# Folded query weights for two groups of the second layer, clips on GpSimd, gates spread by a matmul

## The chip, the cores and the metric

One Trainium2 chip, 8 cores. Each core runs the whole program on one element of the batch; the cores exchange nothing. The time is that of the slowest core, in microseconds on the device.

## The reference, cut to what matters

```python
x = x + tanh(g_xattn[0]) * xattn0(layernorm(x), ctx)      # with rope on the queries
x = x + tanh(g_ffn[0])   * ffn0(layernorm(x))             # ternary weights, activations in 8 bits
x = x + tanh(g_xattn[1]) * xattn1(layernorm(x), ctx)      # no rope on the queries
x = x + tanh(g_ffn[1])   * ffn1(x)                        # f16 activations
# xattn1, for each of 16 heads h (S=112 rows, D=512, K=128, Q=384, R=64, D_C=128, L=375):
q_hk  = x @ Wq.T                # 112 x 128 of a head
q_big = q_hk @ w_kc_q           # 112 x 384
q_r   = q_big @ W_qr            # 112 x 64
k_r   = kv_rope @ W_kr          # 375 x 64
attn  = softmax(q_r @ k_r.T)
ctx_c = attn @ kv_rope          # 112 x 128
out   = sum over h of (ctx_c @ w_kc_kv) @ Wo.T
```

## The kernel before, in words

Each layer's 16 heads are worked in 4 groups of 4 (`HG`, `GROUPS`); group numbers G run from 0 to 3 in layer 0 and 4 to 7 in layer 1. Rows of x lie on 112 partitions. Every engine has its own program, written out by hand in the order in which it runs, and the engines meet at semaphores. Some of a wait's count is a group's number.

Layer 0, for a group: `qh` (queries, 16 f32 matmuls), `qb` (12), rope products on VectorE (`rope_of`) and their sums on GpSimd (`rope_sums`), `qr_`, `qd_` (queries in the space of the context, 4 matmuls), then `step(G)`: four heads of `scores` (3 f16 matmuls on high and low halves), each followed by the maximum and the normalising on VectorE and the exponential on ScalarE, then `turn` (transposes of the probabilities), `pv`, `lat_` and `out_`. `step(G)` also places the next group's queries and the last group's output between the heads, as work for TensorE while a softmax runs.

In layer 1 there is no rope, so the kernel folds w_kc_q, W_qr and W_kr into one 128x128 matrix a head beforehand: `wt` and `v_` (in a group: 12 and 4 matmuls), copied to `v_of(G)` by ScalarE. Then `qh(G)` gives the queries and `qd_(G)` multiplies them by that matrix. `qh(4)` and `qd_(4)` stand alone between the norm and `step(4)`; the heads of `qh(5)` stand around and in `step(4)`. `keep_warm` issues matmuls that nobody reads.

The feed-forward weights of layer 0 come in 8 chunks of two halves, index i from 0 to 15 (i below 8: up, the others: down). For each half: the sum of absolute values (`absolute`, twelve on ScalarE, four on VectorE), after eight of them the mean's inverse (`sum_abs`, `total`, `inverse`), rounding to int32 (`round_`, ScalarE) and a clip to -1..1 in bf16 (`ternary`, VectorE). Lists handed to `step` on ScalarE and VectorE (`extra`) say which of these run at which place of a step; `more(k)` runs the k-th list.

The feed-forward layer of layer 0 is quantised. VectorE makes the moments; GpSimd takes a power (`f0_pow`, L1335) that VectorE needs for the scale at L1230; L1232 makes the quantised input. Up matmuls (L725), bias, gelu, squares, a second power on GpSimd (`hpow`, L1341), four quarters of `hq` (L1273), their transposes (L738) and `down` (L685) in two column parts. b2 is scaled on GpSimd (L1332) and added to x there (L1339).

SP issues all loads in one queue, in the order of its program, each behind the wait that frees its buffer (`load_wq` and so on, L285 to L320). Loads that nobody waits for yet stand in the same queue as those wanted at once. The gates are loaded by L340, two values broadcast to 128 partitions, twice.

```python
for n, g in (("g_xattn", 0), ("g_ffn", 2)):
    sp.dma_start(gates[:, g:g + 2], w[n].to_broadcast([P, 2])).then_inc(gates_in, 16)
```

## Time and profile before

| | us |
|---|---|
| three runs | 229.68, 230.5, 219.25 |
| their median | 229.68 |
| the profiled execution | 218.88 |
| its span, slowest core (core 4) | 217.1 |
| spans of the other cores | 212.3 to 215.5 |

| engine | busy us | share |
|---|---|---|
| TensorE matmul | 194.9 | 90% |
| VectorE | 124.2 | 57% |
| ScalarE | 120.2 | 55% |
| GpSimd | 15.7 | 7% |

How to read it: PE is TensorE's matmuls, PEld its weight loads, DVE VectorE, ACT ScalarE, POOL GpSimd, SP the queue that issues the loads. All times are microseconds from the span's start, unless ns. An f32 matmul shows as two records, an f16 or bf16 one as one. A row's "idle before" is what the engine waited, with the engine and line that released it. L numbers are lines of the kernel before; the clock is the granted one, 1.00 for 2.4 GHz and 0.50 for 1.2 GHz.

### The profile page before, as it was taken

To read this page: it belongs to the slowest core of one execution; us is meant where nothing else is said; L and a number is where in the kernel's file an instruction comes from. 1 tells how busy PE (TensorE), PEld (TensorE's weight loads), DVE (VectorE), ACT (ScalarE), POOL (GpSimd) and SP (SyncE) were. 2 spreads that over 40 slices of the span, in tenths; PEclk is the share of its full clock that TensorE was granted. 3 is DMA by queue.
4 is the path that set the end of the run, shared out by engine and by line. 5 is a ranking of instruction groups with operands and counts; after the bars stand their busy time and mean duration, and the time that the engine had idled before them with its cause. 6 is when DMAs were issued, how large, how long until landed. Compare 5 with 4: busy or idle time off the path is not lost.

```text
span 217.1 us, 3777 instructions; the slowest of 8 cores (212.3 to 217.1 us)
## 1 busy us (share of the span) xinstructions
PE 194.9 (90%) x1518; PEld 156.7 (72%) x1518; DVE 124.2 (57%) x282; ACT 120.2 (55%) x239; POOL 15.7 (7%) x23
## 2 busy tenths in 40 slices
PE   8498999749999998599879788999999999998994
PEld 7397897738678773376647668986878876767983
DVE  1109383326324967845786855077987886926603
ACT  2010357963379558665946671258777597563810
POOL 1005004000400040001120100000000000000000
PEclk9759999996999999889979999999999999999999
DMA  4999999499999999939999979998602405010001
GB/s 96 247 339 320 326 347 317 153 336 336 318 352 342 325 343 352 363 95 246 282 340 279 328 257 326 319 326 349 242 0 62 183 0 196 8 34 0 3 3 42
DMA packets 10416, 49.54 MB, mean 228 GB/s; under 512 B 1552, under 2 KB 2160, under 8 KB 6432
## 3 DMA queue, kind: packets, MB, share of 16 engines
q1 hardware_dynamic: 10400, 49.31, 69.5%
q8 instruction: 12, 0.20, 0.3%
q14 instruction: 4, 0.03, 0.1%
HBM read 49.08 MB, written 0.23 MB: 227 GB/s over the span
## 4 chain that ended last, share of the span: by engine, by line
PE 35%; issue 31%; DMA 16%; DVE 9%; SPq 3%; ACT 3%; POOL 1%; POOLq 0%; DVEq 0%
DMA kcq<-in_kcq 13%; PE ps L590 5%; PE ps L429 4%; DMA wq<-in_wq 4%; PE ps L444 3%; PE ps L780 3%; PE ps L768 3%; PE ps L725 2%; PE ps L559 2%; PE ps L544 2%; PE ps L487 2%; SPq L340 2%; PE ps L473 2%; PE ps L576 1%; DVE stat L1252 1%
## 5 line engine op out<-in xcount | busy, mean ns | idle before, releaser
L429 PE MATMUL ps<-xnT,wq 128*128 128x112 f32 x256 | 34.6, 290 | 3.7 <-DMA wq<-in_wq 3.3
L429 PEld LDWEIGHTS ps<-xnT,wq 128*128 128x128 f32 x256 | 33.2, 205 | 5.0 <-DMA wq<-in_wq 3.9
L590 PE MATMUL ps<-wo,lat 128*112 128x384 f32 (+2 forms) x104 | 31.4, 434 | 0.2 <-ACT lat L803 0.2
L796 ACT ACTIVATE prob<-ps,mxn 112x375 f32<-112x375 f32 x32 | 18.2, 570 | 17.4 <-DVE mxn L1058 17.3
L1058 DVE TENSOR_REDUCE mxn<-ps 112x1 f32<-112x375 f32 x32 | 17.2, 546 | 17.0 <-PE ps L535 16.6
L535 PE MATMUL ps<-kvT,qd 128*112 128x375 f16 x96 | 20.8, 328 | 1.8 <-ACT prob L796 1.6
L590 PEld LDWEIGHTS ps<-wo,lat 128*112 128x112 f32 x104 | 15.9, 178 | 8.6 <-issue 2.4
L675 PE MATMUL ps<-ones 128*128 128x128 f32 x144 | 19.8, 297 | 1.0 <-POOL half_neg L1323 1.0
L1031 DVE SCALAR_TENSOR_TENSOR ffn<-ffn 128x512 f16<-128x512 f32 x32 | 20.2, 685 | 0.4
L675 PEld LDWEIGHTS ps<-ones 128*128 128x128 f32 x144 | 18.8, 211 | 1.3 <-POOL half_neg L1323 1.0
L1072 DVE TENSOR_TENSOR roped<-ps,ropeq 128x448 f32<-128x448 f32 (+1 forms) x30 | 13.7, 523 | 9.0 <-PE ps L457 8.8
L859 ACT ACTIVATE ffn<-ffn,stat 128x1024 int32<-128x1024 f32 x16 | 17.7, 1140 | 0.0
L832 ACT ACTIVATE probT<-ps 125x448 f16<-125x448 f32 (+1 forms) x24 | 11.3, 541 | 10.1 <-PE ps L544 10.1
L535 PEld LDWEIGHTS ps<-kvT,qd 128*112 128x112 f16 x96 | 11.1, 131 | 7.7 <-ACT prob L796 4.7
L1031 DVE SCALAR_TENSOR_TENSOR qd<-ps,qd 128x448 f16<-128x448 f32 x8 | 5.0, 624 | 20.1 <-ACT qd L817 20.1
L868 ACT ACTIVATE ffn<-ffn 128x1024 f16<-128x1024 f32 x16 | 16.0, 1049 | 0.0
L1319 POOL TENSOR_TENSOR roped<-roped 128x448 f32<-128x448 f32 (+1 forms) x10 | 9.9, 1013 | 62.9 <-DVE roped L1072 62.9
L1065 DVE TENSOR_SCALAR prob<-prob,rinv 112x375 f32<-112x375 f32 x32 | 13.3, 416 | 1.1
L444 PE MATMUL ps<-qhk,kcq 128*128 128x112 f32 x72 | 10.6, 309 | 3.3 <-DMA kcq<-in_kcq 3.1
L444 PEld LDWEIGHTS ps<-qhk,kcq 128*128 128x128 f32 x72 | 10.1, 221 | 4.2 <-DMA kcq<-in_kcq 3.4
L544 PEld LDWEIGHTS ps<-ident,prob 112*125 112x125 f32 x96 | 11.4, 191 | 1.9 <-DVE prob L1065 1.0
L842 ACT ACTIVATE ffn<-ffn 128x1024 bf16<-128x1024 f32 x12 | 12.5, 1046 | 0.0
(135 smaller groups left out, 277.0 us busy)
## 6 DMA issues: line engine op xcount, KB each, us to landing
ffn<-in_ffn SPq DMA_DIRECT2D x16, 1024.0 KB, 16.4
wo<-in_wo SPq DMA_DIRECT2D x8, 1024.0 KB, 13.0
wq<-in_wq SPq DMA_DIRECT2D x7, 1024.0 KB, 10.5
kcq<-in_kcq SPq DMA_DIRECT2D x8, 768.0 KB, 15.0
qrkr<-in_qrkr SPq DMA_DIRECT2D x4, 640.0 KB, 22.1
kckv<-in_kckv SPq DMA_DIRECT2D x8, 256.0 KB, 13.7
qrkr<-in_qrkr SPq DMA_DIRECT2D x4, 512.0 KB, 8.0
wq<-in_wq SPq DMA_DIRECT2D x4, 256.0 KB, 8.1
```

The costliest lines, as they stand in the source:

```text
L429: last = nc.tensor.matmul(ps[:, qh_bank(G, h), h * S:(h + 1) * S], wq[:, G % 2, h, c], xnT[:, c], start=(c == 0), stop=(c == DK - 1))
L444: last = nc.tensor.matmul(ps[:, QBB + j, h * S:(h + 1) * S], kcq[:, G % 2, at:at + P], qhk[:, h], start=True, stop=True)
L535: last = nc.tensor.matmul(ps[0:S, SC[h % 2], 0:L], qd16[:, i, at:at + S], kvT16[:, k], start=(t == 0), stop=(t == 2))
L544: last = nc.tensor.transpose(ps[0:LP, TRB[c], h * S:(h + 1) * S], prob[0:S, h, c * LP:(c + 1) * LP], ident[0:S, 0:S])
L590: last = nc.tensor.matmul(ps[0:S, bank, cols], lat[:, G % 2, h], wo[:, G % 2, h, cols], start=(first and h == 0), stop=(final and h == HG ...
L675: nc.tensor.matmul(ps[:, bank, 0:P], ones[:, :], ones[:, :], start=True, stop=True)
L796: nc.scalar.activation(prob[0:S, h, :], ps[0:S, SC[h % 2], 0:L], ACT.Exp, bias=mxn[0:S, h:h + 1], accum_out=rsum[0:S, h:h + 1]).then_inc(e ...
L859: nc.scalar.activation(whole(n)[:, half], raw(n)[:, half], ACT.Copy, scale=winv[:, g:g + 1]).then_inc(rounded, 1)
L868: nc.scalar.activation(ffn16[:, n, 0, half], raw(n)[:, half], ACT.Copy, scale=W_SCALE).then_inc(f1_high, 1)
L1031: return nc.vector.scalar_tensor_tensor(dst, src, scale, high, ALU.mult, ALU.subtract)
L1058: nc.vector.tensor_reduce(mxn[0:S, h:h + 1], ps[0:S, SC[h % 2], 0:L], AX_X, ALU.max, negate=True).then_inc(max_done, 1)
L1072: last = nc.vector.tensor_tensor(roped[:, dst, cols].rearrange("p (h s) -> p h s", h=count), ps[:, QBB + j if bank is None else bank, cols ...
```

## The change

1. Groups 4 and 5 (`FOLDED`) no longer make queries. Their weights Wq come in another layout, and `fold` multiplies each head's by its key matrix: 4 f32 matmuls of 128x128x128 a head, eight heads (k from 0 to 7). ScalarE takes the result times 16 as an f16 high half (`take_fold`), VectorE the low half (`fold_lows`), both into wq's own space. `qd_folded` multiplies high and low halves of the normed x by them, 48 f16 matmuls a group, in place of `qh` and `qd_`. The head k=0 to 4 are folded in the feed-forward layer, k=5 ahead of step 4, 6 and 7 in step 4. Their PSUM banks are `FOLDB`: fold 4 uses bank 6, which `down` writes next.
2. The clips run on GpSimd, behind and between its other work. Roundings 12 to 15 move from ScalarE to VectorE. Five absolutes stay on ScalarE, eleven run on VectorE, at other places of the steps.
3. The gates are loaded as one row and spread to 128 partitions by a matmul with ones, early; tanh reads them from PSUM.
4. Loads: ffn chunks of layer 0 are issued later, kcq(6) and qrkr(6) ahead of wq(4), and b2 behind b1.
5. In layer 0's last step `wt(4)`, `v_(4)` and part of `out_(2)` stand earlier; fewer warm-ups in the feed-forward layer.

```diff
-ABS_ON_ACT = 12
+ROUNDED_ON_ACT, ABS_ON_ACT = 12, (0, 2, 4, 6, 14)
...
+FOLD_SCALE = 16.0
+FOLDED = (GROUPS, GROUPS + 1)
...
-WARM_START, WARM_ROPE, WARM_GELU, WARM_NORM = 10, 3, 14, 11
+WARM_START, WARM_ROPE, WARM_GELU, WARM_NORM = 10, 3, 12, 11
...
+        FOLDB = (2, 7, 4, 5, 6, 4, 7, 4)
...
+                if G - 2 in FOLDED:
+                    sp.wait_ge(qd_done, G - 1)
+                elif G >= 2:
...
+            for n, g in (("g_xattn", 0), ("g_ffn", 2)):
+                sp.dma_start(gates_row[:, g:g + 2], w[n]).then_inc(gates_in, 16)
             load_wq(1)
             load_kcq(1)
             load_kckv(0)
             load_qrkr(1)
-            load_ffn(0, 0, 3)
+            load_ffn(0, 0, 1)
             load_wq(2)
-            load_ffn(0, 3, 4)
-            for n, g in (("g_xattn", 0), ("g_ffn", 2)):
-                sp.dma_start(gates[:, g:g + 2], w[n].to_broadcast([P, 2])).then_inc(gates_in, 16)
+            load_ffn(0, 1, 3)
             load_kcq(2)
             load_wo(0)
...
+            load_ffn(0, 3, 4)
...
+            load_kcq(6)
+            load_qrkr(6)
             load_wq(4)
-            load_kcq(6)
-            sp.wait_ge(rope_mul, QK * GROUPS)
-            sp.dma_start(b2[0:S], w["b2"].to_broadcast([S, D])).then_inc(b2_in, 16)
-            load_qrkr(6)
             sp.wait_ge(terned, 2 * 2)
             for i in range(2):
                 sp.dma_start(b1[i][0:S], w["b1"][:, i * F // 2:(i + 1) * F // 2]
                              .to_broadcast([S, F // 2])).then_inc(b1_in, 16)
+            sp.wait_ge(rope_mul, QK * GROUPS)
+            sp.dma_start(b2[0:S], w["b2"].to_broadcast([S, D])).then_inc(b2_in, 16)
...
+            def fold(k):
+                G, h = fold_of(k)
+                if h == 0:
+                    pe.wait_ge(wq_in[G % 2], 16 * ((G + G % 2) // 2))
+                    pe.wait_ge(v_out, G + 1 - GROUPS)
+                if k == 1:
+                    pe.wait_ge(first_added, 1)
+                if FOLDB[k] in FOLDB[:k]:
+                    pe.wait_ge(fold_low, k - FOLDB[:k][::-1].index(FOLDB[k]))
+                if k == HG + 1:
+                    pe.wait_ge(v_out, GROUPS)
+                for c in range(DK):
+                    last = nc.tensor.matmul(ps[:, FOLDB[k], c * DC:(c + 1) * DC],
+                                            wqk[:, G % 2, h, c * P:(c + 1) * P],
+                                            v_of(G)[:, h % 2, h // 2], start=True, stop=True)
+                last.then_inc(fold_done, 1)
+            def qd_folded(G):
+                for h in range(HG):
+                    pe.wait_ge(fold_low, HG * (G - GROUPS) + h + 1)
+                    for t, (i, k) in enumerate(((0, 0), (1, 0), (0, 1))):
+                        for c in range(DK):
+                            if G == GROUPS and h == 0 and c % 2 == 0:
+                                if t == 0:
+                                    pe.wait_ge(xn_high, c // 2 + 1)
+                                if t == 2:
+                                    pe.wait_ge(xn_low, c // 2 + 1)
+                            last = nc.tensor.matmul(ps[:, QDB, h * S:(h + 1) * S],
+                                                    wq16[:, G % 2, h, i, c], xn16[:, k, c],
+                                                    start=(t == 0 and c == 0),
+                                                    stop=(t == 2 and c == DK - 1))
+                last.then_inc(qd_done, 1)
...
+                if G == GROUPS:
+                    fold(6)
                 qh(n, gap0)
                 if before and not queries:
                     out_(G - 1, (0,))
                 scores(G, 1)
+                if G == GROUPS:
+                    fold(7)
                 qh(n, gap1)
                 if before and not queries:
                     out_(G - 1, (1,))
                 scores(G, 2)
                 if queries and before and ly == 0:
...
                 if queries and before and ly == 0:
                     qb(n, 0)
+                if last_of_0:
+                    wt(GROUPS)
                 scores(G, 3)
-                if last_of_0:
-                    total(1)
...
-                    wt(GROUPS)
+                    out_(G - 1, (2,))
+                    v_(GROUPS)
                 if G in (GROUPS, 2 * GROUPS - 1):
                     keep_warm(WARM_SOFTMAX[G == GROUPS], lat_bank(G))
                 turn(G)
-                if G == 1:
-                    total(0)
+                if last_of_0:
+                    total(1)
                 if before and queries:
                     out_(G - 1, (1,))
-                if last_of_0:
-                    v_(GROUPS)
                 pv(G)
                 if last_of_0:
                     wt(GROUPS + 1)
                 if queries and ly == 0:
                     qr_(n)
-                if last_of_0:
-                    out_(G - 1, (2,))
                 if ly == 0:
                     lat_(G)
                 if last_of_0:
                     out_(G - 1, (3,))
-                if queries:
+                if queries and n in FOLDED:
+                    qd_folded(n)
+                elif queries:
                     qd_(n)
+                if G == 1:
+                    total(0)
...
+            pe.wait_ge(gates_in, 32)
+            nc.tensor.matmul(ps[:, QHB, 0:4], ones[0:1, :], gates_row[:, :], start=True,
+                             stop=True).then_inc(gates_spread, 1)
...
             wt(GROUPS + 2)
+            fold(0)
+            fold(1)
...
+            pe.wait_ge(fold_low, 2)
             wt(GROUPS + 3)
-            keep_warm(WARM_GELU, DOWN[0][0])
-            v_(GROUPS + 3)
-            keep_warm(WARM_GELU // 2, DOWN[0][0])
+            fold(2)
+            fold(3)
+            keep_warm(WARM_GELU, FOLDB[4])
+            fold(4)
...
+                if i == 1:
+                    pe.wait_ge(fold_low, 5)
+                    pe.wait_ge(wt_out, GROUPS)
                 down(DOWN[0], i - 1)
+            v_(GROUPS + 3)
...
-            qh(GROUPS, (0, 1, 2, 3))
-            qh(GROUPS + 1, (0,))
-            qd_(GROUPS)
-            qh(GROUPS + 1, (1,))
+            qd_folded(GROUPS)
+            fold(5)
...
-            step(3, spread(round_, 6, 1, 1, 0, 2, 2))
...
+            step(3, [[], [], [(absolute, 14)], [(round_, 7)], [(round_, 9), (round_, 10), (round_, 11)],
+                     [(round_, 8)]])
...
-            norm_out(1, xnT[:, :, :])
-            take_qh(GROUPS)
+            for i in range(2):
+                act.wait_ge(n_turned, 2 + i + 1)
+                nc.scalar.activation(xn16[:, 0, 2 * i:2 * i + 2].rearrange("p c s -> p (c s)"),
+                                     ps[:, NORMB[i], 0:2 * S], ACT.Copy).then_inc(xn_high, 1)
+            act.wait_ge(xn_low, 1)
+            nc.scalar.activation(xnT[:, 0:2].rearrange("p c s -> p (c s)"),
+                                 ps[:, NORMB[0], 0:2 * S], ACT.Copy).then_inc(xn_copied, 1)
             take_qd(GROUPS)
+            take_fold(5)
             for G in range(GROUPS, 2 * GROUPS - 1):
-                step(G, spread(w_high, 4 * (G - GROUPS), 0, 0, 0, 2, 2))
+                places = spread(w_high, 4 * (G - GROUPS), 0, 0, 0, 2, 2)
+                if G == GROUPS:
+                    places[1].append((take_fold, 6))
+                    places[2].append((take_fold, 7))
+                step(G, places)
...
+            def fold_lows(k):
+                G, h = fold_of(k)
+                dve.wait_ge(fold_high, k + 1)
+                low_half(wq16[:, G % 2, h, 1].rearrange("p c k -> p (c k)"), ps[:, FOLDB[k], :],
+                         wq16[:, G % 2, h, 0].rearrange("p c k -> p (c k)"),
+                         FOLD_SCALE).then_inc(fold_low, 1)
...
-            step(3, [[(absolute, 15)], [(sum_abs, 1)], [(inverse, 1)], [(ternary, 5)],
-                     [(ternary, 6), (ternary, 7), (ternary, 8), (ternary, 9), (add_first, 0),
-                      (ternary, 10)], []])
...
+            step(3, [[], [], [(absolute, 15), (sum_abs, 1)], [(inverse, 1)],
+                     [(round_, 12), (round_, 13), (round_, 14), (round_, 15), (add_first, 0)], []])
...
-            ternary(15)
+            fold_lows(3)
+            fold_lows(4)
...
             qd_low(GROUPS)
+            fold_lows(5)
...
-                step(G, [[], [], lows[0:2] if G > GROUPS else [], [], lows[2:5], lows[5:8]]
+                step(G, [[(fold_lows, 6)] if G == GROUPS else [], [(fold_lows, 7)] if G == GROUPS else [],
...
-            for G in range(1, GROUPS):
-                rope_sums(G)
+            def clip(lo, hi):
+                for i in range(lo, hi):
+                    n, half, _ = weights_of(i)
+                    if i < ROUNDED_ON_ACT:
+                        pool.wait_ge(rounded, i + 1)
+                    else:
+                        pool.wait_ge(dve_rounded, i + 1 - ROUNDED_ON_ACT)
+                    if i >= 4:
+                        pool.wait_ge(terned, i - 3)
+                    nc.gpsimd.tensor_scalar(tern(n)[:, half], whole(n)[:, half], 1.0, -1.0, ALU.min,
+                                            ALU.max).then_inc(terned, 1)
+            rope_sums(1)
+            rope_sums(2)
+            clip(0, 3)
+            rope_sums(3)
+            clip(3, 8)
             pool.wait_ge(b2_in, 16)
             pool.wait_ge(gates_done, 1)
             nc.gpsimd.tensor_scalar(b2[0:S], b2[0:S], gates[0:S, 2:3], 1.0, ALU.mult,
                                     ALU.mult).then_inc(b2_gated, 1)
+            clip(8, 11)
             pool.wait_ge(f0_var, 1)
             nc.gpsimd.tensor_tensor(DD, VE, half_neg[0:S, 0:1], ALU.pow).then_inc(f0_pow, 1)
+            clip(11, 13)
             pool.wait_ge(xq_made, 1)
             pool.wait_ge(b2_gated, 1)
             nc.gpsimd.tensor_tensor(x[0:S, :], x[0:S, :], b2[0:S], ALU.add).then_inc(xb_made, 1)
+            clip(13, 16)
```

GpSimd's queue in layer 0's end and the feed-forward layer, before, from the last rope sum (ropeq holds b2, stat the moments):

```order
L1319 TENSOR_TENSOR roped<-roped 128x448 [waits rope_mul]
L1319 TENSOR_TENSOR roped<-roped 128x448
L1332 TENSOR_SCALAR ropeq<-ropeq,gates 112x512 [waits gates_done,b2_in]
L1335 TENSOR_TENSOR stat<-stat,half_neg 112x1 [waits f0_var]
L1339 TENSOR_TENSOR x<-x,ropeq 112x512 [waits f0_b2_gated,f0_xq]
L1341 TENSOR_TENSOR stat<-stat,half_neg 112x2 [waits f0_hvar]
```

and now, from the last of the clips 4 to 7:

```order
L1452 TENSOR_SCALAR ffn<-ffn 128x1024 [waits terned,w_rounded] x4
L1462 TENSOR_SCALAR ropeq<-ropeq,gates 112x512 [waits gates_done,b2_in]
L1452 TENSOR_SCALAR ffn<-ffn 128x1024 [waits terned,w_rounded] x3
L1466 TENSOR_TENSOR stat<-stat,half_neg 112x1 [waits f0_var]
L1452 TENSOR_SCALAR ffn<-ffn 128x1024 [waits terned,w_rounded]
L1452 TENSOR_SCALAR ffn<-ffn 128x1024 [waits terned,w_rounded_on_vector]
L1471 TENSOR_TENSOR x<-x,ropeq 112x512 [waits f0_b2_gated,f0_xq]
L1452 TENSOR_SCALAR ffn<-ffn 128x1024 [waits terned,w_rounded_on_vector] x3
L1474 TENSOR_TENSOR stat<-stat,half_neg 112x2 [waits f0_hvar]
```

Eight clips (ffn<-ffn) now stand between b2's scaling and the second power, three of them ahead of the first.

VectorE's queue where the quarters of hq are made (ffn<-roped), before:

```order
L1269 TENSOR_SCALAR roped<-roped,stat 112x512
L1273 TENSOR_SCALAR ffn<-roped 112x512 [waits dve_chain]
L1273 TENSOR_SCALAR ffn<-roped 112x512 [waits f0_odd_quarters_scaled]
L1269 TENSOR_SCALAR roped<-roped,stat 112x512
L1273 TENSOR_SCALAR ffn<-roped 112x512 [waits dve_chain]
L1273 TENSOR_SCALAR ffn<-roped 112x512 [waits f0_odd_quarters_scaled]
L1117 TENSOR_SCALAR ffn<-ffn 128x1024 [waits w_rounded]
L1276 RECIPROCAL stat<-stat 112x1
```

and now (wq<-ps,wq are low halves of folds):

```order
L1375 TENSOR_SCALAR roped<-roped,stat 112x512
L1379 TENSOR_SCALAR ffn<-roped 112x512 [waits dve_chain]
L1379 TENSOR_SCALAR ffn<-roped 112x512 [waits f0_odd_quarters_scaled]
L1375 TENSOR_SCALAR roped<-roped,stat 112x512
L1379 TENSOR_SCALAR ffn<-roped 112x512 [waits dve_chain]
L1379 TENSOR_SCALAR ffn<-roped 112x512 [waits f0_odd_quarters_scaled]
L1131 SCALAR_TENSOR_TENSOR wq<-ps,wq 128x512 [waits wq_v_high] x2
L1383 RECIPROCAL stat<-stat 112x1
```

In the place of the last clip there are two low halves, on which the first down matmul waits.

VectorE's queue in step 4, from its first maximum (mxn), before:

```order
L1058 TENSOR_REDUCE mxn<-ps 112x1 [waits sc_done] x2
L1063 RECIPROCAL rinv<-rsum 112x1 [waits exp_done]
L1065 TENSOR_SCALAR prob<-prob,rinv 112x375 [waits recip_done]
L1058 TENSOR_REDUCE mxn<-ps 112x1 [waits sc_done]
L1063 RECIPROCAL rinv<-rsum 112x1 [waits exp_done]
L1065 TENSOR_SCALAR prob<-prob,rinv 112x375 [waits recip_done]
L1058 TENSOR_REDUCE mxn<-ps 112x1 [waits sc_done]
L1063 RECIPROCAL rinv<-rsum 112x1 [waits exp_done]
L1065 TENSOR_SCALAR prob<-prob,rinv 112x375 [waits recip_done]
L1063 RECIPROCAL rinv<-rsum 112x1 [waits exp_done]
L1065 TENSOR_SCALAR prob<-prob,rinv 112x375 [waits recip_done]
L1031 SCALAR_TENSOR_TENSOR probT<-ps,probT 125x448 [waits tr_high] x3
```

and now, from the low half of fold 5:

```order
L1131 SCALAR_TENSOR_TENSOR wq<-ps,wq 128x512 [waits wq_v_high]
L1166 TENSOR_REDUCE mxn<-ps 112x1 [waits sc_done] x2
L1171 RECIPROCAL rinv<-rsum 112x1 [waits exp_done]
L1173 TENSOR_SCALAR prob<-prob,rinv 112x375 [waits recip_done]
L1131 SCALAR_TENSOR_TENSOR wq<-ps,wq 128x512 [waits wq_v_high]
L1166 TENSOR_REDUCE mxn<-ps 112x1 [waits sc_done]
L1171 RECIPROCAL rinv<-rsum 112x1 [waits exp_done]
L1173 TENSOR_SCALAR prob<-prob,rinv 112x375 [waits recip_done]
L1166 TENSOR_REDUCE mxn<-ps 112x1 [waits sc_done]
L1171 RECIPROCAL rinv<-rsum 112x1 [waits exp_done]
L1173 TENSOR_SCALAR prob<-prob,rinv 112x375 [waits recip_done]
L1131 SCALAR_TENSOR_TENSOR wq<-ps,wq 128x512 [waits wq_v_high]
```

Three low halves stand ahead of the first maximum, ahead of the third and ahead of the last normalise.

## Rows read from the trace of the kernel before

**Rows 1.** The page's first line.
```profile
span 217.1 us, 3777 instructions; the slowest of 8 cores (212.3 to 217.1 us)
```

**Rows 2.** The chain that ended last: start us, us, what held it.
```profile
20.57 27.59 DMA kcq<-in_kcq
```

**Rows 3.** Windows: stretch, each engine's busy us, granted clock, DMA share, GB/s.
```profile
core 4: us, PE busy (x) PEld busy (x) DVE busy (x) ACT busy (x) POOL busy (x), PEclk, DMA share, GB/s
36.00:46.00 10.00, 7.98 (x79) 7.05 (x75) 3.02 (x8) 8.19 (x18) 0.00 (x0) 1.00 0.62 216
48.00:90.00 42.00, 38.81 (x261) 28.33 (x261) 25.24 (x55) 26.36 (x52) 4.83 (x4) 0.96 1.01 341
98.00:107.00 9.00, 9.00 (x76) 6.25 (x74) 5.26 (x10) 6.67 (x10) 0.69 (x1) 1.00 1.02 248
49.60:53.00 3.40, 3.40 (x18) 3.40 (x17) 2.37 (x8) 1.70 (x4) 0.00 (x0) 0.50 0.97 335
90.60:94.00 3.40, 3.40 (x28) 3.05 (x29) 0.71 (x4) 0.28 (x1) 0.00 (x0) 0.50 0.45 188
```

**Rows 4.** TensorE's timeline: start us, us, group, idle time before it and its releaser.
```profile
39.88 1.15 PE L429 MATMUL ps<-xnT,wq 128*128 128x112 f32 x8 [1.13 <-DMA wq<-in_wq]
...
48.20 1.15 PE L444 MATMUL ps<-qhk,kcq 128*128 128x112 f32 x8 [3.09 <-DMA kcq<-in_kcq]
```

**Rows 5.** Tile ffn on VectorE: instructions and ns of one.
```profile
L1093 DVE TENSOR_REDUCE stat<-ffn x4: 1210/1211/1214, 77.2 to 87.0; 128x1 f32<-128x1024 f32 x4
```

**Rows 6.** SP's timeline at wq(4), and the DMA view of that window.
```profile
83.56 0.43 SPq L288 DMA_DIRECT2D wq<-in_wq  x1
...
wq<-in_wq SPq DMA_DIRECT2D x1, 1024.0 KB, 10.5
```

**Rows 7.** GpSimd's timeline, and its two-input additions by shape.
```profile
101.34 0.69 POOL L1332 TENSOR_SCALAR ropeq<-ropeq,gates 112x512 f32<-112x512 f32 x1 [23.02 <-DMA ropeq<-in_b]
...
107.27 0.72 POOL L1335 TENSOR_TENSOR stat<-stat,half_neg 112x1 f32<-112x1 f32 x1 [5.24 <-DVE stat L1222]
...
122.57 1.08 POOL L1341 TENSOR_TENSOR stat<-stat,half_neg 112x2 f32<-112x2 f32 x1 [11.36 <-DVE stat L1257]
...
L1319 POOL TENSOR_TENSOR roped<-roped 128x448 f32<-128x448 f32 x6 | 7.1, 1196 | 50.4 <-DVE roped L1072 50.4
```

**Rows 8.** VectorE's timeline, feed-forward layer of layer 0.
```profile
108.72 0.16 DVE L1230 SCALAR_TENSOR_TENSOR stat<-stat 112x1 f32<-112x1 f32 x1
...
109.44 0.43 DVE L1232 TENSOR_SCALAR xn<-roped 112x512 bf16<-112x512 f32 x1
...
126.81 0.43 DVE L1273 TENSOR_SCALAR ffn<-roped 112x512 bf16<-112x512 f32 x1 [0.43 <-ACT roped L970]
```

**Rows 9.** TensorE's timeline there: warm-ups, transposes, first down matmuls.
```profile
117.67 3.39 PE L675 MATMUL ps<-ones 128*128 128x128 f32 x28
...
125.13 0.76 PE L738 MATMUL ps<-identb,ffn 112*128 112x112 bf16 x8 [1.20 <-DVE ffn L1273]
...
126.13 0.86 PE L685 MATMUL ps<-ffn 128*112 128x384 bf16 x4 [0.24 <-ACT ffn L975]
```

**Rows 10.** Groups by line and shape: busy us, mean ns of one.
```profile
L1031 DVE SCALAR_TENSOR_TENSOR ffn<-ffn 128x512 f16<-128x512 f32 x32 | 20.2, 685 | 0.4
...
L768 PE MATMUL ps<-probT,ffn 128*128 128x112 f16 x128 | 6.5, 213 | 0.3 <-ACT probT L791 0.3
```

**Rows 11.** Timelines of ScalarE, VectorE and TensorE, head of layer 1.
```profile
134.01 0.36 ACT L791 ACTIVATE xnT<-ps 128x224 f32<-128x224 f32 x1 [3.32 <-PE ps L407]
...
141.84 1.03 DVE L1058 TENSOR_REDUCE mxn<-ps 112x1 f32<-112x375 f32 x2 [0.46 <-PE ps L535]
...
146.80 1.56 PE L544 MATMUL ps<-ident,prob 112*125 112x112 f32 x12 [0.18 <-DVE prob L1065]
...
150.04 1.04 PE L520 MATMUL ps<-qhk,v_sb 128*128 128x112 f32 x8
...
151.41 1.12 PE L576 MATMUL ps<-ctxT,kckv 128*128 128x112 f32 x8 [0.32 <-ACT ctxT L900]
```

154 lines of the change are left out of this document (96 added, 58 removed).

## The prediction

> **What bounds the kernel now.** I read the page first, then the chain that ended last, then the windows and each engine's timeline where the chain changes hands. The span is 217.1 us of the profiled execution's 218.88, so 1.8 us lie around it [rows 1]. Against that execution I sum; it stands at the fastest of the three runs shown (219.25) and 4.7% under their median of 229.68, so my number is one for an undisturbed run.
>
> Layer 0's first half is bound by the weight stream. The chain has 27.59 us until kcq(2) lands, which is queued right behind the two gates broadcasts [rows 2]. The windows say why: from 36 to 46 us the queues moved 216 GB/s, from 48 to 90 us 341 GB/s [rows 3]. So the two broadcasts cost 10 x (341 - 216) = 1250 KB of stream, 1250 / 341 = 3.7 us. TensorE pays for it with idle times of 1.13 us (wq(2)) and 3.09 us (kcq(2)) [rows 4], and after the second its granted clock is 0.50, the 1.2 GHz level, from 49.6 to 53.0: 3.4 us at half speed lose 1.7 us. From there to 85 us TensorE is the bound; then softmax, which waits for VectorE, then TensorE again to 105 us. The feed-forward layer is a chain of short steps on VectorE, ScalarE and GpSimd with TensorE between them. Layer 1's attention is bound by TensorE from 152 us on; only its first step (141.8 to 146.8) is a softmax with warm-up matmuls beside it.
>
> **The change part by part.**
>
> A, layer 0. The gates come as two small loads, spread by one matmul: the 3.7 us return to the stream. ffn chunks are queued later, so kcq(2) lands 6 to 7 us earlier than at 48.2 while TensorE wants it 1.1 us earlier. TensorE gains 1.1 + 3.1 + 1.7 = 5.9 us by the third step. Seven absolutes go from ScalarE to VectorE (1.21 us each [rows 5]), sixteen clips leave VectorE, four roundings join it. In step 3 no absolute stands between the maxima any more, and wt(4) is made beside the softmax, not behind it, so the half-clock stretch 90.6 to 94.0 [rows 3] and some 3.2 us of waiting can go: up to 4.9 us more, 10.8 in all. What comes next decides what that is worth.
>
> B, GpSimd takes the clips, and its queue is strictly in order: b2's scaling, clips 8 to 10, then the power that the quantised input waits for. b2's load now stands behind kcq(6), qrkr(6), wq(4) and b1. In before wq(4) is issued at 83.56 and lands 10.5 us later, at 94.1 [rows 6]. Take off 3.7; kcq(6) and qrkr(6), 1311 KB, now stand ahead of it, 3.8 us at 341 GB/s: 94.2. b1 and b2, 1147 KB, come behind; the stretch in which before loads them runs at 248 GB/s [rows 3]: 4.6 us, so b2 lands at 98.8. GpSimd: scaling 0.69 for 512 columns (it took 23.02 us of waiting for b2 even in before) [rows 7]. A clip has 1024 columns: twice 0.69 is 1.38, less an instruction's fixed part; I take 1.3. Ends: 1.2, and 2.5 if it goes like the two-input additions (1.196 us for 448 columns). Three clips 3.9, the power 0.72: done at 98.8 + 0.7 + 3.9 + 0.7 = 104.1. From there VectorE needs 109.44 + 0.43 - 108.72 = 1.15 to the quantised input [rows 8]: 105.3 with the semaphores, against 109.87. **Gain 4.6 us**, not 5.9 or 10.8: even with only 5.9 TensorE's side is ready first. Later clips are done in time: 11 and 12, the addition (twice a clip at most) and 13 to 15 end near 113, and the second power, at 122.57 in before [rows 7], is wanted at 117.9.
>
> The Trainium skill (GPSIMD Engine Reference, section 3.1) reports 769 ns for 512 elements at 1.8 cycles each; the row of this trace has 694 ns. By the page's rate a clip would take about 1.54 us, an estimate, and the input would be ready 0.7 us later.
>
> C, folds in the feed-forward layer. A fold is four f32 matmuls 128x128x128; fourteen such warm-ups take 3.39 us [rows 9], so 0.97 each. Folds 0 and 1 fill 1.9 us ahead of the quantised input, 2 to 4 take the place of warm-ups: nothing on the path. Their high copies and the low halves 0 to 2 replace roundings and clips of like size. Low halves 3 and 4 don't hide: they stand behind VectorE's last hq quarter (126.81 + 0.43 = 127.24), 2 x 0.685 [rows 8, 10], end at 128.6 in before's time, and down's first chunk, which used to start at 126.13 [rows 9], now waits for both, since down's bank is fold 4's. **Cost 2.5 us.** Down itself takes the 3.7 us it took (v(7) comes in, the waits inside go). Lower end 2.0, upper 3.0.
>
> D, the clock there. In before TensorE idled 1.20 us ahead of the transposes [rows 9]; now from the end of fold 4 to down, some 5 us, it has two batches of four transposes. The idle time of 3.09 us was followed by 3.4 us at 0.50 [rows 3, 4]. A whole such stretch over down costs 1.7; part of it may fall into the idle time: I take **+1.2**, ends 0 and 1.7. The up matmuls started low before and will again: 0, ends -1.7 and +1.5.
>
> E, the head of layer 1. Same start, transposes done at 134.0. Two copies of 0.36 and two low halves of 0.39 let 48 f16 matmuls at 6.45/128 = 0.050 us [rows 10] run to 137.0; copy and low half of qd, with fold 5 (0.97) on TensorE meanwhile, put the first maximum at 138.7, where it stood at 141.84 [rows 11]: 3.1 us gained. Then three low halves stand between the maxima on VectorE. The fifth goes ahead of the first maximum: 139.5. The sixth waits for ScalarE's copy behind exp 1 and holds the third maximum back by 1.0. The seventh waits for the copy behind exp 3 (about 0.6) and adds 0.7 ahead of the last normalise: 1.3. The old way from first maximum to turn is 146.80 - 141.84 = 5.0; the new turn starts at 139.5 + 5.0 + 1.0 + 1.3 = 146.8. **The 3.1 us are all given back.** Behind pv, from 150.04, 48 matmuls (2.4 us) stand where four f32 ones stood and the next matmul began at 151.41: **+1.0 us** on a stretch bound by TensorE. Ends -1.0 and +1.5.
>
> F, the clock in that step: six warm-ups end 3.3 us before the turn, where 0.18 us were idle [rows 11]. **+0.6**, ends 0 and 1.7.
>
> The Trainium skill (TensorE: Matmul & The Clock Gate, Part 1) has the low clock as the default, which sustained activity releases; by that both idle stretches would cost near 1.7 and the sum would be 1.6 us higher. This trace has the fall behind 3.09 us and none behind 1.20.
>
> Sum: 217.1 - 4.6 + 2.5 + 1.2 + 1.0 + 0.6 = 217.8, plus 1.8: **219.6 us**, no change.
>
> **Rivals.**
> R1, faster: b2 lands early or clips hide, and TensorE's whole 10.8 us arrive: 217.8 - 6.2 = 211.6, so 213.4 us. For it: where the stream ends is my estimate over five loads, and clips 0 to 7 have 20 us of idle GpSimd. Against: b2 must land by 92.6, and 23 us of waiting for it stand in before.
> R2, slower: int32 input and bf16 output make a clip on GpSimd 3 us, more than twice my row. Then the first power ends at 109.2 and the input is 5.1 us later than I have it; clips 11 to 15, the addition behind them, end at 125.5, 2.5 us after the second power is wanted (123.0). 219.6 + 5.1 + 2.5 = 227.2 us. The trace has no int32 operation on GpSimd, only the 1.196 us row speaks for it. It decides from 2.4 us a clip, where the time passes 223.
> R3: the folding gives what its matmul count says (layer 1 loses 40 f32 matmuls, at the 0.9 us that four of them took from 150.04 [rows 11] 9 us, and gets 96 of 0.050 and three folds, 7.7), because clock and low halves stay hidden: 219.6 - 1.8 - 1.0 = 216.8 us.
>
> **Chances.** Forecast 0.42, R3 0.15, R1 0.28, R2 0.15. A measurement here can tell about 2% (4.4 us) from no change. Forecast and R3 lie within it but for their edges; so faster 0.31, same 0.53, slower 0.16. Range: R1's 213.4 to the costs' upper ends (D, F +1.6, clips at 2.5 us +3.6, E +0.5) 225.5.
>
> **What would show it.** Right: GpSimd waits for b2 until 98 to 100 and VectorE idles before the scaling by DD; down's first chunk starts behind two low halves of wq; TensorE has a 3 us gap before layer 1's first turn. Step B is wrong if f0_pow runs at once behind f0_var; R2 if a clip takes over 2.4 us; A if kcq(2) is still waited for; E if the turn comes within 11 us of the transposes.

## The result, and the profile after

The changed kernel is slower: 229.75 us (229.03 to 230.02) beside 218.76 and 219.25 us for the kernel before on the same chip; the ratio is 1.0485, 95% interval 1.0439 to 1.0531. 219.6 us (213.4 to 225.5) had been forecast. Its profiled execution has a span of 227.7 us where before had 217.1 [rows 1]. In two of the three batches of experiments some cores of nearly every run were held at a lower clock than the rest; a whole run's time is given below only where none was held, and "cores" is the median over the dies whose four cores all stayed above 0.92. The three batches ran on three chips, each with the kernel before beside it: e1 to e4, then e5 to e7 and c1, then e8, e9, c2 and c3. The changed kernel itself was timed only with the result, so a time of an experiment beside its 229.75 us compares two chips.

The GpSimd timeline of the changed kernel (start, length, instruction, in brackets the idle time before it and what ended it) has the largest part of the loss in one row:

```profile
90.18 1.36 POOL L1452 TENSOR_SCALAR ffn<-ffn 128x1024 bf16<-128x1024 int32 x1 [8.65 <-ACT ffn L946]
104.58 0.70 POOL L1462 TENSOR_SCALAR ropeq<-ropeq,gates 112x512 f32<-112x512 f32 x1 [13.03 <-DMA ropeq<-in_b]
105.23 3.05 POOL L1452 TENSOR_SCALAR ffn<-ffn 128x1024 bf16<-128x1024 int32 x3
108.24 0.56 POOL L1466 TENSOR_TENSOR stat<-stat,half_neg 112x1 f32<-112x1 f32 x1
```

GpSimd stands for 13.03 us at b2's scaling, runs the three clips that had come due in the meantime, and only then makes the power (L1466). In before the power stood ready behind the scaling and waited 5.24 us for VectorE [rows 7]; now VectorE waits for the power, as its timeline says:

```profile
108.91 0.92 DVE L1337 SCALAR_TENSOR_TENSOR stat<-stat 112x1 f32<-112x1 f32 x1 [8.85 <-POOL stat L1466]
109.86 1.24 DVE L1338 TENSOR_SCALAR roped<-roped,stat 112x512 f32<-112x512 f32 x1
111.14 0.43 DVE L1339 TENSOR_SCALAR xn<-roped 112x512 bf16<-112x512 f32 x1
...
127.85 0.43 DVE L1379 TENSOR_SCALAR ffn<-roped 112x512 bf16<-112x512 f32 x1 [0.44 <-ACT roped L1060]
128.19 1.28 DVE L1131 SCALAR_TENSOR_TENSOR wq<-ps,wq 128x512 f16<-128x512 f32 x2
```

The last row is low halves 3 and 4. On TensorE (rows that answer to [rows 9, 11]):

```profile
111.62 0.56 PE L790 MATMUL ps<-identb,xn 112*128 112x112 bf16 x4 [10.58 <-DVE xn L1339]
...
129.53 1.53 PE L752 MATMUL ps<-ffn 128*112 128x384 bf16 x4 [2.60 <-DVE wq L1131]
...
140.03 0.60 PE L431 MATMUL ps<-ident,xn 112*128 112x112 f32 x4 [0.36 <-DVE xn L1126]
...
153.10 2.86 PE L609 MATMUL ps<-ident,prob 112*125 112x112 f32 x12 [3.05 <-DVE prob L1173]
155.75 2.45 PE L626 MATMUL ps<-probT,kvn 125*128 125x448 f16 x6
```

Three idle times, 10.58, 2.60 and 3.05 us, and the windows show what the clock did around each (columns: window, length, busy time and instructions of the five engines, granted clock, DMA share, GB/s):

```profile
104.60:111.60 7.00, 0.00 (x0) 0.00 (x0) 2.62 (x4) 0.00 (x0) 6.22 (x7) 0.50 0.96 317
111.60:115.00 3.40, 3.38 (x17) 2.23 (x18) 1.81 (x5) 1.14 (x2) 3.35 (x4) 0.52 0.91 317
115.00:128.40 13.40, 10.44 (x93) 8.51 (x91) 10.27 (x24) 9.90 (x24) 1.64 (x2) 1.00 0.74 262
128.40:135.30 6.90, 5.77 (x28) 3.98 (x28) 1.42 (x4) 1.09 (x2) 0.00 (x0) 0.51 0.54 169
135.30:152.40 17.10, 14.03 (x145) 12.29 (x142) 9.67 (x24) 7.62 (x17) 0.54 (x1) 1.00 0.81 230
152.40:159.20 6.80, 6.10 (x22) 4.07 (x23) 4.17 (x9) 3.52 (x5) 0.00 (x0) 0.50 0.55 195
```

On this core, core 2, down and the first turn with its PV run at 1.2 GHz, for 6.9 and 6.8 us, not 3.4. It is the worst of the eight. On the other seven the low stretch around down lasts 3.4 us; at the turn or in the PV behind it five have one of 3.4 us, and cores 6 and 7 have none, behind the same idle time of 3.05 us. Core 0 around down, then core 6 at its turn and PV:

```profile
128.50:131.90 3.40, 3.39 (x17) 2.43 (x18) 0.30 (x2) 0.54 (x1) 0.00 (x0) 0.51 0.59 195
154.80:158.20 3.40, 3.37 (x24) 2.17 (x25) 1.93 (x4) 2.64 (x5) 0.00 (x0) 1.00 0.77 263
154.83 1.56 PE L609 MATMUL ps<-ident,prob 112*125 112x112 f32 x12 [3.05 <-DVE prob L1173]
```

A single core is a poor yardstick here: the profiled core of before was its slowest (217.1 us, the eight have a median of 213.4). So I read the same points of all eight cores' timelines. The table has the median (us) over the cores that were not held (all eight, but four of e2, two of e4, and six of e5, e6, e7 and c1) of: x complete (the start of L1120 of the changed kernel, the last moments of the residual); from there to xq (end of L1339); to the first up matmul; to the first down matmul; down, until its last matmul ends; to the transposes of layer 1's norm; to the first turn; to the first scores of group 5; to the end; and the span. Columns of medians don't add up exactly, and x differs from batch to batch as well as from kernel to kernel.

| kernel | x | to xq | to up | to down | down | to transposes | to turn | to scores | to end | span |
|---|---|---|---|---|---|---|---|---|---|---|
| before | 103.5 | 3.08 | 1.06 | 15.18 | 4.58 | 2.86 | 13.23 | 5.56 | 64.7 | 213.4 |
| changed | 98.0 | 14.66 | 1.69 | 17.33 | 6.54 | 2.87 | 13.07 | 8.08 | 65.2 | 226.6 |
| e1_b2_early | 97.8 | 4.22 | 2.01 | 15.52 | 6.54 | 2.87 | 13.07 | 8.08 | 65.2 | 214.6 |
| e2_pow_first | 96.8 | 4.22 | 1.05 | 15.62 | 6.73 | 2.87 | 13.07 | 8.64 | 65.1 | 214.9 |
| e8_clips_behind | 99.4 | 3.08 | 1.64 | 15.77 | 6.51 | 2.87 | 13.07 | 8.08 | 65.1 | 215.9 |
| e3_bank | 97.0 | 13.40 | 1.70 | 15.61 | 4.93 | 2.87 | 13.07 | 8.07 | 65.2 | 220.5 |
| e9_warm_down | 100.5 | 11.14 | 1.70 | 16.91 | 4.88 | 2.87 | 13.07 | 9.29 | 65.2 | 225.8 |
| e4_warm_turn | 96.8 | 13.37 | 1.69 | 17.50 | 6.48 | 2.87 | 13.07 | 6.55 | 65.2 | 223.6 |
| e5_lows_late | 97.1 | 13.11 | 1.70 | 17.21 | 6.49 | 2.87 | 10.99 | 6.55 | 65.3 | 221.6 |
| e7_before_gates | 103.4 | 3.08 | 1.06 | 13.52 | 5.30 | 2.85 | 13.23 | 5.57 | 64.7 | 213.6 |
| e6_b2_early_no_fold | 97.3 | 4.22 | 1.06 | 14.83 | 4.58 | 2.85 | 13.24 | 5.56 | 64.7 | 207.7 |
| c1_all | 98.3 | 4.22 | 2.48 | 13.81 | 4.93 | 2.87 | 10.99 | 6.55 | 65.3 | 209.3 |
| c2_all_clips_behind | 99.4 | 3.08 | 1.65 | 14.14 | 4.94 | 2.87 | 10.99 | 6.55 | 65.3 | 209.9 |
| c3_no_fold | 98.2 | 3.08 | 1.15 | 14.36 | 4.58 | 2.86 | 13.23 | 5.57 | 64.7 | 208.1 |

The change brings x 5.6 us forward and then loses 11.6 us on the way to xq, 0.6 to up, 2.2 ahead of down, 2.0 in it, 2.5 between turn and scores, and 0.5 later. In the changed kernel and its variants "to xq" hangs on when b2 lands, and moves by up to 3.5 us from batch to batch with the same code; so the experiments are read column by column.

### The profile page after: what moved, and what is told of

The parts are those of the page before. It is cut to its first block, busy times and chain, and to the rows that moved or that the text cites. A ratio compares the mean times of both kernels' runs of the same rounds, so it can differ in the third digit from the quotient of the medians.

```text
span 227.7 us, 3927 instructions; the slowest of 8 cores (224.3 to 227.7 us)
## 1 busy us (share of the span) xinstructions
PE 198.2 (87%) x1582; PEld 158.1 (69%) x1582; DVE 133.5 (59%) x287; ACT 114.4 (50%) x229; POOL 31.5 (14%) x39
## 4 chain that ended last, share of the span: by engine, by line
issue 44%; PE 31%; DVE 13%; POOL 5%; DMA 4%; ACT 1%; SPq 1%; POOLq 0%; DVEq 0%
PE ps L455 6%; DMA wq<-in_wq 4%; POOL ffn L1452 3%; PE ps L859 3%; PE ps L847 3%; DVE roped L1180 2%; PE ps L600 2%; PE ps L752 2%; PE ps L622 2%; PE ps L800 2%; DVE prob L1173 2%; PE ps L470 2%; PE ps L499 1%; PE ps L609 1%; DVE stat L1358 1%
## 5 line engine op out<-in xcount | busy, mean ns | idle before, releaser
L455 PE MATMUL ps<-xnT,wq 128*128 128x112 f32 x192 | 26.7, 294 | 2.3 <-DMA wq<-in_wq 2.0
L455 PEld LDWEIGHTS ps<-xnT,wq 128*128 128x128 f32 x192 | 25.7, 209 | 3.2 <-DMA wq<-in_wq 2.7
L1452 POOL TENSOR_SCALAR ffn<-ffn 128x1024 bf16<-128x1024 int32 x16 | 16.8, 1062 | 23.1 <-ACT ffn L946 23.1
L742 PE MATMUL ps<-ones 128*128 128x128 f32 x126 | 17.5, 300 | 1.0 <-POOL half_neg L1438 1.0
L919 ACT ACTIVATE probT<-ps 125x448 f16<-125x448 f32 (+1 forms) x24 | 11.6, 542 | 11.9 <-PE ps L609 11.9
L742 PEld LDWEIGHTS ps<-ones 128*128 128x128 f32 x126 | 16.7, 214 | 1.1 <-POOL half_neg L1438 1.0
L609 PE MATMUL ps<-ident,prob 112*125 112x112 f32 x96 | 13.5, 296 | 3.3 <-DVE prob L1173 3.2
L609 PEld LDWEIGHTS ps<-ident,prob 112*125 112x125 f32 x96 | 12.3, 206 | 5.5 <-DVE prob L1173 5.4
L1173 DVE TENSOR_SCALAR prob<-prob,rinv 112x375 f32<-112x375 f32 x32 | 14.8, 464 | 1.1
L946 ACT ACTIVATE ffn<-ffn,stat 128x1024 int32<-128x1024 f32 x12 | 13.3, 1144 | 1.1 <-DVEq L1219 1.1
L1429 POOL TENSOR_TENSOR stat<-stat,half_neg 112x1 f32<-112x1 f32 x3 | 1.6, 545 | 87.8 <-DVE stat L1124 87.8
```

Of the source, the lines that this page charges most:

```text
L455: last = nc.tensor.matmul(ps[:, qh_bank(G, h), h * S:(h + 1) * S], wq[:, G % 2, h, c], xnT[:, c], start=(c == 0), stop=(c == DK - 1))
L609: last = nc.tensor.transpose(ps[0:LP, TRB[c], h * S:(h + 1) * S], prob[0:S, h, c * LP:(c + 1) * LP], ident[0:S, 0:S])
L742: nc.tensor.matmul(ps[:, bank, 0:P], ones[:, :], ones[:, :], start=True, stop=True)
L1173: nc.vector.tensor_scalar(prob[0:S, h, :], prob[0:S, h, :], rinv[0:S, h:h + 1], None, ALU.mult).then_inc(prob_done, 1)
L1452: nc.gpsimd.tensor_scalar(tern(n)[:, half], whole(n)[:, half], 1.0, -1.0, ALU.min, ALU.max).then_inc(terned, 1)
```

## The experiments

Each is the changed kernel but for what its diff shows, unless it says otherwise.

**b2 early.** Theory: the wait for b2 at the head of GpSimd's queue holds the quantised input. Rival: the stream is the bound, and the wait only moves.

```diff
             load_wo(3)
+            sp.wait_ge(rope_mul, QK * GROUPS)
+            sp.dma_start(b2[0:S], w["b2"].to_broadcast([S, D])).then_inc(b2_in, 16)
             load_kcq(6)
...
-            sp.wait_ge(rope_mul, QK * GROUPS)
-            sp.dma_start(b2[0:S], w["b2"].to_broadcast([S, D])).then_inc(b2_in, 16)
             load_kcq(7)
```

> The load of b2 is issued ahead of kcq(6), qrkr(6) and wq(4) instead of behind them and b1. Theory 1 (the wait for b2 at the head of GpSimd's queue sets the quantised input): b2 is there before 98, GpSimd's scaling no longer waits 13.03 us, f0_pow ends at about 99.0, right behind f0_var (98.4), and with the two slowed VectorE steps (0.92 and 1.24) xq is there at about 101.6 instead of 111.57: about 218 to 221 us against the changed kernel's 229.75. Rival (the stream is the bound and the wait only moves): kcq(6), qrkr(6), wq(4) and b1 land later by what b2 takes, the two foldings, the up matmuls or the biases wait for them instead, and no more than 3 us are gained, 227 us or above.

Measured: 218.46 us, beside 217.39, 218.58 and 219.7 of the kernel before; cores 214.7 against 213.8. GpSimd of this kernel (core 6), with no wait for b2 and the power right behind f0_var, which ends at 99.16:

```profile
92.13 1.12 POOL L1462 TENSOR_SCALAR ropeq<-ropeq,gates 112x512 f32<-112x512 f32 x1
93.22 1.04 POOL L1452 TENSOR_SCALAR ffn<-ffn 128x1024 bf16<-128x1024 int32 x1
95.13 2.24 POOL L1452 TENSOR_SCALAR ffn<-ffn 128x1024 bf16<-128x1024 int32 x2 [0.87 <-ACT ffn L946]
99.24 0.72 POOL L1466 TENSOR_TENSOR stat<-stat,half_neg 112x1 f32<-112x1 f32 x1 [1.88 <-DVE stat L1329]
```

x to xq falls from 14.66 to 4.22 us. Up to down falls too, from 17.33 to 15.52, although the low halves still hold down: in the changed kernel the up matmuls run at 0.50, in whole or in part, on all eight cores behind the long idle time, and here on none. The rival is right to a small degree: on this core TensorE waits 1.89 us for wq(4) ahead of the first folding, and xq to up is 2.01 us at the median.

**Power first.** The same wait taken away on GpSimd instead of in the loads.

```diff
             clip(3, 8)
-            pool.wait_ge(b2_in, 16)
-            pool.wait_ge(gates_done, 1)
-            nc.gpsimd.tensor_scalar(b2[0:S], b2[0:S], gates[0:S, 2:3], 1.0, ALU.mult,
-                                    ALU.mult).then_inc(b2_gated, 1)
             clip(8, 11)
...
             clip(11, 13)
+            pool.wait_ge(b2_in, 16)
...
```

> All loads as in the changed kernel; on GpSimd the scaling of b2 moves behind f0_pow and two clips, to just ahead of its first use. Theory 1: f0_pow ends at about 99.0 although b2 lands at about 104.6, xq at about 101.6, TensorE's 10.58 us of idle time ahead of the transposes is near 0 to 1, and the time is that of the run with b2 early, 218 to 221 us. Rival (b1, kcq(7) and wq(5) land too late for an earlier start): up starts early but its biases or foldings 2 to 4 wait for b1, kcq(7) or wq(5); 224 us or more. Were the clips beside VectorE the larger part of the delay, xq would stay at 108 or later.

Measured: 219.71 us; cores 215.2 against 213.8. x to xq is 4.22 us again, with b2's scaling at 105.0. Two different cures, one result: the queue's order is the cause, 10.4 us of it. What is left above before's 3.08 is one row of VectorE (core 1):

```profile
100.34 1.30 DVE L1337 SCALAR_TENSOR_TENSOR stat<-stat 112x1 f32<-112x1 f32 x1
```

1.30 us for a step on one column that took 0.16 in before. It ends at 101.64, as clip 12 does on GpSimd (clips 11 and 12 together take 2.04 us from 99.58).

**Clips behind xq.** The kernel with the power first, and clips 11 and 12 wait for xq as well.

```diff
-            clip(11, 13)
             pool.wait_ge(xq_made, 1)
+            clip(11, 13)
```

> The run with f0_pow first, and clips 11 and 12 now wait for the quantised input too, so that no GpSimd clip runs beside VectorE between f0_var and xq. Theory (a clip on GpSimd slows a VectorE step beside it, 1.30 against 0.16 us for L1337): L1337 takes 0.16 again, x to xq takes 3.08 us as in the kernel before instead of 4.22, and the cores' median falls by up to 1.1 us from 214.9 (or by 0.1, where the foldings' wait for wq(4) takes its place: up starts at 103.7 on such a core). Rival (the long L1337 is the wait for f0_pow seen in another way, as the power ends at 99.6): x to xq stays at 4.2.

Measured: ratio to before 0.9999 (0.9958 to 1.0040). x to xq is 3.08 us on every core, and the row on core 5:

```profile
101.75 0.16 DVE L1337 SCALAR_TENSOR_TENSOR stat<-stat 112x1 f32<-112x1 f32 x1
```

The power ends 0.7 us before either row begins, so the 1.30 us were not a wait for it; the clips beside the step had cost 1.14 us. Half of that arrives: xq to up grows from 1.05 to 1.64, since TensorE is still at foldings 0 and 1 when xq is there (core 0: they end at 104.5, xq at 104.1). On that core the granted clock was 0.81 there, and the two foldings took 2.42 us for the 2.05 of the changed kernel, so in part this is the clock of this batch. With GpSimd's order alone put right the changed kernel is as fast as the kernel before, no faster.

**Another bank.** Is it low halves 3 and 4 that hold down?

```diff
-        FOLDB = (2, 7, 4, 5, 6, 4, 7, 4)
+        FOLDB = (2, 7, 4, 5, 4, 4, 7, 4)
...
-                    pe.wait_ge(fold_low, 5)
                     pe.wait_ge(wt_out, GROUPS)
                 down(DOWN[0], i - 1)
+            pe.wait_ge(fold_low, 5)
             v_(GROUPS + 3)
```

(The warm-ups go on writing down's bank, which is no longer FOLDB[4].)

> Folding 4 is made in bank 4 instead of bank 6, so that the first down matmuls do not wait for its low half; v_(GROUPS + 3), behind three quarters of the down matmuls, waits for it instead. Theory (step C: the two low halves behind hq hold the down matmuls): the wait of 2.60 us ahead of down goes to about 0.3, down begins at about 127.2 instead of 129.5, TensorE's clock may stay high through it (then 3.7 us instead of 6.9), and the time falls by 2.3 (clock unchanged) to 5.5 us: 224 to 227.5. Rival (hq itself, 1 us later than before, and the low clock of the up stage are what costs): down begins as early, but ends late for its clock, 227.5; or the wait goes over to v_(GROUPS + 3) and the last quarter, and less than 1 us is gained, 229 or above.

Measured: 224.35 us; cores 220.6. TensorE in it:

```profile
127.81 0.37 PE L815 MATMUL ps<-identb,ffn 112*128 112x112 bf16 x4 [1.09 <-DVE ffn L1379]
128.02 0.82 PE L752 MATMUL ps<-ffn 128*112 128x384 bf16 x4
```

No wait ahead of down, and four matmuls in 0.82 instead of 1.53 us. Up to down is 15.61 instead of 17.33 us, down 4.93 instead of 6.54: 3.3 us together, inside the theory's range; the rest of the difference in time lies ahead of up, where x and b2 came earlier on this chip. This run takes away wait and low clock together.

**Warm down.** It parts them: the wait stays and is filled with warm-up matmuls.

```diff
                 if i == 1:
+                    keep_warm(10, 3)
                     pe.wait_ge(fold_low, 5)
```

> The changed kernel with 10 warm-up matmuls (20 passes, 2.4 us) in TensorE's wait of 2.60 us ahead of the first down matmul; the wait for the low halves itself stays. It parts the two costs of step C and D, the wait and the clock. Theory (D: the clock falls for the idle time in that wait): down starts as late (17.3 us behind up), but takes 4.6 to 4.9 us instead of 6.54; the cores' median falls from 226.5 (changed kernel) or, with the faster granted stretch of this chip, to 223 to 224.5. Rival (the low clock comes from the idle time ahead of up or whatever TensorE does): down stays at 6.5, 225.5 to 226.5.

Measured: ratio 1.0391 (1.0305 to 1.0478), against 1.0485 (1.0439 to 1.0531) for the changed kernel on another chip; the intervals overlap, so the columns have to tell. TensorE (core 6):

```profile
129.31 2.46 PE L742 MATMUL ps<-ones 128*128 128x128 f32 x20
132.08 0.86 PE L752 MATMUL ps<-ffn 128*112 128x384 bf16 x4 [0.31 <-DVE wq L1132]
```

Down takes 4.88 us on all eight cores although it starts nearly as late (16.9 us behind up, not 17.3). Filling the idle time keeps the clock up, and the low clock costs 1.7 us in down; the wait alone, from the run before, about as much. But most of the 1.7 us does not arrive: turn to scores is 9.29 instead of 8.08 us, since on six of the eight cores the low clock from the turn on now lasts 6.8 us, where in the changed kernel it did on one. From xq to the first scores of group 5 the columns fall by 0.9 us in all.

**Warm turn.** The same question at the first turn of layer 1.

```diff
-WARM_SOFTMAX = (10, 6)
+WARM_SOFTMAX = (10, 16)
```

> 16 warm-up matmuls instead of 6 ahead of the turn in the first step of layer 1 (32 passes, about 4 us, over the 3.05 us in which TensorE idles). Theory (step F: the granted clock falls for that idle time): the clock stays at 1.0 from 152 to 160, the turn takes 1.56 instead of 2.86, PV 2.2 instead of 3.8, the folded product about 1.9 instead of 2.58: about 3 us less, 226.8. Rival 1 (the clock falls here whatever TensorE does): durations unchanged, 229.75 or, where the warm-ups run over the end of the wait, up to 1 us more. Rival 2: a wait behind (ctxT or wo) takes the gain, 229.

Measured: 227.29 us; cores 223.4. TensorE (core 0):

```profile
148.16 3.73 PE L742 MATMUL ps<-ones 128*128 128x128 f32 x32
152.71 1.56 PE L609 MATMUL ps<-ident,prob 112*125 112x112 f32 x12 [0.82 <-DVE prob L1173]
154.11 1.35 PE L626 MATMUL ps<-probT,kvn 125*128 125x448 f16 x6
```

Turn, PV and the folded product run at full clock, and turn to scores is 6.55 instead of 8.08 us. That median rests on two cores, and two of eight cores of the changed kernel have 6.55 without the warm-ups. The six held cores of this run bear it out: 7.62 us on each, at a granted clock of 0.81, where the four held ones of the run with the power first have 8.92. The theory's mechanism holds; its 3 us were those of the profiled core, the median core loses 1.5.

**Low halves late.** Do low halves 5 to 7 give back what the folded product saves?

```diff
-                step(G, [[(fold_lows, 6)] if G == GROUPS else [], [(fold_lows, 7)] if G == GROUPS else [],
-                         lows[0:2] if G > GROUPS else [], [], lows[2:5], lows[5:8]]
+                step(G, [[], [], lows[0:2] if G > GROUPS else [],
+                         [(fold_lows, 5), (fold_lows, 6), (fold_lows, 7)] if G == GROUPS else [],
+                         lows[2:5], lows[5:8]]
```

(fold_lows(5) ahead of the step is gone, FOLDB[7] is 3, and this step's warm-ups write bank 6.)

> The low halves of foldings 5, 6 and 7 (three VectorE operations of 0.64 us) move from the head of layer 1 and from between the softmax steps to behind the low halves of the turned probabilities; folding 7 goes to bank 3 for that. Theory (step E: these three low halves give back what the folded query product saved): the first maximum comes 0.6 us earlier and the turn 1.9 us earlier against the transposes of the norm (13.07 to about 11.2 us), the wait ahead of the turn falls from 3.05 to about 1.2 us and with it perhaps the low clock goes: 2 to 4.5 us less than the changed kernel, 225.3 to 227.8. Rival (they are only moved, and the folded product of group 5, behind PV, now waits for them): the turn is earlier but the first scores of group 5 are not, 229.5.

Measured: cores 221.7. Transposes to turn is 10.99 instead of 13.07 us, the idle time ahead of the turn 0.97, and the clock stays up without one more warm-up: turn to scores 6.55 on all six cores read. Together 3.6 us, and the first scores of group 5 are earlier by all of it; the rival falls.

**Gates alone.** The kernel before with only the gates as a row, spread by a matmul, and their broadcasts gone.

```diff
-                sp.dma_start(gates[:, g:g + 2], w[n].to_broadcast([P, 2])).then_inc(gates_in, 16)
+                sp.dma_start(gates_row[:, g:g + 2], w[n]).then_inc(gates_in, 16)
```

(The two loads stand behind load_qrkr(0); matmul and tanh as in the changed kernel.)

> The kernel before, with one part of the change alone: the gates are loaded as one row of 16 bytes behind the first qrkr and spread by a matmul with ones, and the two broadcasts of them are gone from the middle of layer 0's loads. Theory (step A: the broadcasts cost the stream 3.7 us, and TensorE waits for kcq(2)): kcq(2) lands about 3 to 4 us earlier, the waits of TensorE at 39.88 and 48.20 shrink by as much, and the kernel is 2.5 to 4 us faster than before, 215 to 216.5 against 218.6. Rival (the gain in layer 0 goes into a later wait, for wq(4), b2 or GpSimd's rotary sums): less than 1 us.

Measured: cores 213.1 against 214.6, and in the profile x is complete at 103.4 where before has 103.5. On core 1 TensorE still waits 1.10 us for kcq(2):

```profile
45.40 1.12 PE L446 MATMUL ps<-qhk,kcq 128*128 128x112 f32 x8 [1.10 <-DMA kcq<-in_kcq]
```

In before only the profiled core had waited 3.09 us there [rows 4], the other seven at most as long as core 7:

```profile
45.19 1.03 PE L444 MATMUL ps<-qhk,kcq 128*128 128x112 f32 x7 [1.03 <-DMA kcq<-in_kcq]
```

The gates are worth 1.5 us at most, nearly the rival's case. Nor does the profile show these 1.5 us in layer 0: up to down is 13.52 instead of 15.18 because the up matmuls ran at full clock on four of the six cores read, in before on three of eight.

**Without the folding.** The kernel with b2 early; every fold, its copies and its low halves out, groups 4 and 5 as in the kernel before.

```diff
-FOLDED = (GROUPS, GROUPS + 1)
+FOLDED = ()
...
-            qd_folded(GROUPS)
-            fold(5)
+            qh(GROUPS, (0, 1, 2, 3))
+            qh(GROUPS + 1, (0,))
+            qd_(GROUPS)
+            qh(GROUPS + 1, (1,))
```

> The kernel with b2 early, with the folding taken out: groups 4 and 5 compute their queries as the kernel before did, with its warm-ups around gelu; gates, clips on GpSimd and the order of the loads stay. To be read against the run with b2 early (218.5 us, undisturbed cores 213.0 to 216.3). Theory (steps C, D, F: the folding costs more through the low halves in front of down, the low clock after those waits and the low clock of the turn than the 1.0 us that it saves behind PV): 4 to 7 us faster than with the folding, 211.5 to 214.5. Rival (folding pays, and only GpSimd's queue spoiled it): 1 to 3 us slower than with it, 219.5 to 221.5.

Measured: cores 208.6, against 214.7 with the folding and 214.6 for the kernel before in its batch. As it stands in the change, the folding costs 6.1 us (across two chips; 6.9 if each is taken against the kernel before beside it): down's column, the column ahead of it and those of the turn go back to before's values.

**All repairs.** Power first, another bank and low halves late together, 10 warm-ups ahead of the turn, and wq(4) loaded first:

```diff
-            load_kcq(6)
-            load_qrkr(6)
             load_wq(4)
+            load_kcq(6)
+            load_qrkr(6)
...
-WARM_SOFTMAX = (10, 6)
+WARM_SOFTMAX = (10, 10)
```

> The changed kernel with all repairs: f0_pow ahead of the scaling of b2, wq(4) loaded ahead of kcq(6) and qrkr(6), folding 4 in bank 4, the low halves 5 to 7 behind the turned probabilities, and 10 instead of 6 warm-ups ahead of the turn. If the costs found one at a time add up (about 10 us for the queue, 5 for the bank and the clock in down, 3 to 4 for the turn's clock and the low halves), 210 to 213 us, faster than the kernel before (218.6) by 2.5 to 4%. Rival (they hide one another, or the stream is the bound by then: kcq(7), wq(5) or the weights of layer 1's feed-forward land too late): 215 to 219.

Measured: 213.54 us beside 218.11 of before; cores 209.4 against 214.6. Every column falls as it had in the single runs but xq to up. TensorE on core 5, where up starts 7.5 us behind xq:

```profile
103.48 2.83 PE L515 MATMUL ps<-kcq,qrkr 128*64 128x128 f32 x24 [5.56 <-DMA qrkr<-in_qrkr]
```

With wq(4) ahead of it, qrkr(6) is late for wt(6). The last two kernels leave the loads as the change has them and put clips 11 and 12 behind xq (the diff of that run). The one keeps the folding with its repairs, the other is without it:

```diff
-FOLDED = (GROUPS, GROUPS + 1)
+FOLDED = ()
```

> All repairs with the folding kept: loads in the changed kernel's order, f0_pow first, clips 11 and 12 behind xq, folding 4 in bank 4, low halves 5 to 7 late, 10 warm-ups ahead of the turn. By the stages measured one at a time (x at 97.5, then 3.1, 1.5, 13.8, 4.9, 2.9, 11.0, 6.6 and 65.3): 206.6 us for the cores' median, 208 to 211 for the slowest of a run, about 3.4% faster than the kernel before. Rival (wq(4) holds the foldings and these the up matmuls on some cores): 208 to 210 for the median.

> The same without the folding: gates, GpSimd's clips and the order of loads of the changed kernel, f0_pow first, clips 11 and 12 behind xq, queries of groups 4 and 5 as in the kernel before. By stages (97.3, 3.1, 1.1, 14.8, 4.6, 2.9, 13.2, 5.6, 64.7): 207.3 us for the cores' median. Theory (the folding, repaired, is worth about 1.2 us in layer 1 less 0.5 behind it): 0.3 to 1 us slower than the kernel with all repairs. Rival (what it makes TensorE, ScalarE and the stream do elsewhere costs as much): equal or faster.

Measured: with the folding 212.87 us, ratio 0.9663 (0.9606 to 0.9719); without it 212.87 us, ratio 0.9658 (0.9603 to 0.9714). Both beat both kernels. The repairs of down are not complete: on three of the eight cores of the kernel with the folding the clock still falls in down, which then takes 6.13 to 7.57 us. The folding repaired wins 1.3 us from the transposes to group 5's scores (17.54 against 18.80) and gives 0.4 back in down, 0.5 ahead of up and 0.6 in the rest of layer 1: nothing, as the rival of the last run had it.

## Why the prediction was wrong

**A, as a direction right, in its working wrong.** kcq(2) is no longer waited for and x is complete 5.6 us earlier. But the 5.9 us from the gates' broadcasts came from one core's waits; gates alone moved x by 0.1 us and the time by 1.5. Which of the rest (order of loads, clips off VectorE, wt(4) beside the softmax) brings the 5.6 was not parted.

**B failed; it is the step that decided.** It was right that GpSimd's order makes b2's landing the bound, and a clip takes 1.04 us, less than the 1.3 taken; the Trainium skill's rate for it (GPSIMD Engine Reference, section 3.1), 1.54 us as an estimate, is further off, and R2 fell with it. Wrong was the landing: 104.5, not 98.8. I had added bytes from wq(4)'s issue in before. In the changed kernel SP stands at kcq(6) until 83.59 and at qrkr(6) until 86.54, waiting for TensorE to be done with wt(4) and v(4), whose buffers they fill, and what is behind them is issued only then:

```profile
83.59 0.33 SPq L318 DMA_DIRECT2D kcq<-in_kcq  x1
86.54 0.33 SPq L326 DMA_DIRECT2D qrkr<-in_qrkr  x1
86.91 0.69 SPq L310 DMA_DIRECT2D wq<-in_wq  x1
87.64 1.22 SPq L389 DMA_DIRECT2D ffn<-in_b  x2
88.90 0.55 SPq L392 DMA_DIRECT2D ropeq<-in_b  x1
```

wq(4) landed 11.2 us behind its issue, at 98.1 instead of 94.2, and b2 took 15.6 us. On top came 1.5 us that no term had: the clips slow two VectorE steps behind the power (0.92 and 1.24 for 0.16 and 0.48). Gain 4.6 became a loss of 1.7 on the profiled cores, 5.4 at the median. The forecast also left the up matmuls' clock at 0; behind the long idle time it was low, and with that idle time gone up to down took 1.8 us less at the median (b2 early).

**C, about right.** 2.5 us had been forecast, up to down grew by 2.2, and another bank takes 1.7 back. Down itself took 4.6 us in before, not the 3.7 read there (that is to the start of its last row); the sum has only the difference and does not change.

**D and F, right mechanism, mis-sized.** The clock falls around down on all eight cores and at the turn on six. Down lost 2.0 us instead of 1.2 (1.7 of it the clock's, by the warm-up run), turn to scores 1.5 instead of 0.6. The Trainium skill's low clock as the default (TensorE: Matmul & The Clock Gate, Part 1), by which both would cost near 1.7, was the better guide: the medians of 1.7 and 1.5 agree, but single cores had 0 and 2.8 at the turn. Part of the slip is that one core was read. "None behind 1.20" holds for the profiled core of before; its core 5 has the same 1.20 us ahead of the transposes and the low clock in down, which takes 6.02 us there and 4.57 on six of the eight:

```profile
122.10:125.50 3.40, 3.33 (x14) 2.34 (x15) 0.99 (x4) 1.93 (x5) 0.00 (x0) 0.50 0.65 207
```

**E, right to 0.2 us.** Transposes to turn 13.07 for 13.23, the 2.1 us that the low halves hide found by moving them; behind PV 6.55 at full clock for 5.56, the +1.0 forecast. What it lacked was the question whether they had to stand there.

**R1** needed b2 by 92.6. With the wait for it gone (power first, clips behind xq) the kernel only draws level with before: C, D and F take the rest, so 213.4 us was within reach only with those repaired too. The range's upper end is a slip in adding: its terms come to 225.3, not 225.5, and nothing hangs on it. **R3** fell: with all of it hidden the folding is worth 0, not 2.8.

In the profiled executions (229.87 us against the forecast 219.6) B is 6.3 us of the 10.3. C and D together are 1.1: xq to the end of down took 25.6 us (111.57 to 137.16) where before took 20.8 and the forecast added 3.7. Behind the turn 2.2 came over the forecast (9.4 us from 153.10 to the scores at 162.46, for 5.56 and 1.6; this is the core with the longest low stretch), and the last 0.7 lies in layer 1's rest and around the span.

## What to carry to other kernels

Before work is put on an in-order queue, look for the instruction there that waits for something late, and for who waits behind it: here a scaling that nobody was in a hurry for stood ahead of a power on the path and cost 10.4 us, and moving it behind the power cured that without touching a load. When a landing is estimated, walk the issuing queue wait by wait before adding bytes. And sum over the median of the cores: the slowest core's waits may be its own, and so may its clock. A gap filled in one place can lengthen the low clock in the next, so a repair is worth what arrives behind both.

## What was not expected of the hardware

Clips on GpSimd can hold up a VectorE step beside them by their own length: a step of 0.16 us on one column took 1.30 and ended with the second of two clips, and 0.16 again when they were moved. The Trainium skill has this (SBUF — State Buffer, Who interferes with whom): a VectorE instruction with two SBUF inputs and a GpSimd instruction that reads SBUF take turns, and the second waits for the first to finish. For that step, with its two inputs in SBUF, these runs agree that it waits, but it ended with the second clip (101.64), not with the one that was running when it could start (100.34). The longer step behind it, 1.24 us for 0.48 in the changed kernel, has one such input; it was 0.49 with no clip beside it, and no run shows more of its cause. The rule belonged in step B.

The low clock is not a fixed price of an idle time. Behind the same 3.05 us of idle time ahead of the turn, the eight cores of one execution had none (two cores), 3.4 us (five) or 6.8 us (one) at 0.50. Behind 0.97 or 0.82 us there, no core read had any.
